# Top-k by sign counts and the last product: half-width counts, x2 summed in PSUM, and a written-out order of work

## The diff under test

- The first two of the five counts of a tile go over one half of the columns each, with other Newton factors. The coefficients of a tile's steps come from one GpSimd instruction, so that each next guess is one instruction after its count.
- Every tile has its own buffer for relu(z), the normalised tile and the result; eight buffers instead of two take the Sign passes' unused output.
- x2 (in its two fp16 parts) and b_out (in three bf16 parts) are added by TensorE into the PSUM bank of the last product; GpSimd's two passes per tile for x2 + b_out go. The scale is applied as ScalarE moves the transposed hidden tile, in two halves, for all tiles; VectorE took part in that before. The last pair's product in two fp16 parts becomes the fp32 product that the other tiles have.
- The last normalisation moves from GpSimd to ScalarE, seven tiles of eight. The first two tiles go through the x2 stage one at a time.
- W_out's ternary form is made earlier on VectorE, in four pieces, and partly on GpSimd.
- The loops over pairs become written-out lists of calls in which up to four tiles are interleaved, and most of TensorE's filler products (`keep_warm`) in this stage go.

```diff
-NEWTON = (1.0, 0.8, 0.6, 0.4)
+NEWTON = (1.7, 0.887, 0.75, 0.39)
+COLUMNS = (slice(0, HID // 2), slice(HID // 2, HID), slice(0, HID), slice(0, HID), slice(0, HID))
+COUNTS = len(NEWTON) + 1
+WARM_FIRST = 10
-WARM_FOUND = (10, 0, 12, 0)
...
-            def newton(i, t):
-                pool.wait_ge(counted[i], t + 1)
-                step(pool.tensor_scalar(ne[:, t:t + 1], signs[:, t, i:i + 1], na[:, t, i:i + 1], nb[:, t, i:i + 1],
-                                        ALU.mult, ALU.add))
-                ins = pool.tensor_tensor(nt[:, t, i + 1:i + 2], nt[:, t, i:i + 1], ne[:, t:t + 1], ALU.add)
...
+            def newton(t, i):
+                n = len(NEWTON)
+                held = plan[:, t, 1 + n:2 + n] if i == 0 else ntb[:, t, i:i + 1]
+                if i > 0:
+                    pool.wait_ge(pool_step, held_at[i, t])
+                pool.wait_ge(counted[i], t + 1)
+                pool.tensor_scalar(nt[:, t, i + 1:i + 2], signs[:, t, i:i + 1], plan[:, t, 1 + i:2 + i], held,
+                                   ALU.mult, ALU.add).then_inc(guess[i + 1], 1)
+                pool.wait_ge(guess[i + 1], t + 1)
+                if i + 1 < n:
+                    pool.tensor_tensor(ntb[:, t, i + 1:i + 2], nt[:, t, i + 1:i + 2], plan[:, t, 2 + n + i:3 + n + i],
+                                       ALU.add).then_inc(pool_step, 1)
...
-            def count(i, t):
+            def count(t, i):
+                at = plan[:, t, 0:1] if i == 0 else nt[:, t, i:i + 1]
                 act.wait_ge(guess[i], t + 1)
-                if len(counts) >= 2:
-                    act.wait_ge(*counts[-2])
+                if len(counts) >= 8:
+                    act.wait_ge(*counts[-8])
                 counts.append((counted[i], t + 1))
-                nc.scalar.activation(junk[len(counts) % 2], zp[:, t % 4, :], ACT.Sign, bias=nt[:, t, i:i + 1],
+                nc.scalar.activation(junk[:, len(counts) % 8, COLUMNS[i]], zp[:, t, COLUMNS[i]], ACT.Sign, bias=at,
                                      accum_out=signs[:, t, i:i + 1]).then_inc(counted[i], 1)
...
+            def move_hT(t, part):
+                act.wait_ge(hT_ready, 2 * t + part + 1)
+                if t >= 2:
+                    act.wait_ge(out_ready, t - 1)
+                half = slice(512 * part, 512 * part + 512)
+                nc.scalar.activation(hT[:, t % 2, half], hidden_banks(t)[:, half], ACT.Copy,
+                                     scale=sfin[:, 0:1]).then_inc(hT_act, 1)
+            def final_hat(t):
+                act.wait_ge(x4_shift, t + 1)
+                nc.scalar.activation(xh[:, t, :], out_bank(t), ACT.Identity, bias=ne2[:, t:t + 1],
+                                     scale=rs2[:, t:t + 1]).then_inc(x4_hat, 1)
...
-            for b in range(B + 2):
-                if b < B:
-                    relu(TPB * b)
-                    relu(TPB * b + 1)
...
+            relu(0)
+            count(0, 0)
+            count(0, 1)
+            evac_x2T(2)
+            relu(1)
...
+            count(6, 4)
+            count(7, 4)
+            final_hat(3)
+            move_hT(5, 0)
...
+            quarter = [slice(n, n + HID // 2) for n in range(0, 2 * HID, HID // 2)]
+            ternary(wfin, tfin, 1, quarter[0])
...
-                step(dve.scalar_tensor_tensor(out=x4[:, t % 2, :], in0=bank(6 + t % 2)[:, 0:D], scalar=sfin[:, 0:1],
-                                              in1=xb2[:, t, :], op0=ALU.mult, op1=ALU.add))
-                step(dve.bn_stats(st2[:, t, :], x4[:, t % 2, :]))
+                step(dve.bn_stats(st2[:, t, :], out_bank(t)))
...
+            def begin_out(t):
...
+                nc.tensor.matmul(out_bank(t), sel3[:, :], bout3[:, :], start=True, stop=False)
+                for part in (x2h, x2l):
+                    for k in range(KD):
+                        nc.tensor.matmul(out_bank(t)[:, P * k:P * k + P], part[:, k, P * t:P * t + P], ident_h[:, :],
+                                         start=False, stop=False, skip_group_check=True)
...
-            keep_warm(36, 7)
-            for b in range(B + 1):
...
-                if b == B:
-                    last_product_split(T - 2)
-                    last_product_split(T - 1)
...
+            keep_warm(WARM_FIRST, 5)
+            sum_found(0)
+            synapse(5)
+            transpose_hidden(0)
+            begin_out(0)
...
+            last_product(6)
+            transpose_hidden(7)
+            begin_out(7)
+            last_product(7)
```

More of the change, by code:

```diff
@@ L211, in build @@
         sfin = sb("sfin", [P, 1])
-        lnbo = r("b_out")
+        bo = r("b_out")
         bs = r("b_syn")
@@ L238, in build @@
         zsum = sb("zsum", [P, T])
[L239 to L243, removed]
+        plan = sb("plan", [P, T, len(PLAN)])
+        nt = sb("nt", [P, T, COUNTS])
+        ntb = sb("ntb", [P, T, len(NEWTON)])
+        signs = sb("signs", [P, T, COUNTS])
         tpos = sb("tpos", [P, T])
         m8 = sb("m8", [P, T, 8])
-        j8 = sb("j8", [P, 8])
-        j8b = sb("j8b", [P, 8])
+        j8, j8b = [yT[:, 0, 8 * T * j:8 * T * j + 8 * T].rearrange("p (t n) -> p t n", t=T) for j in range(2)]
         clear = sb("clear", [P, T])
@@ L362, in build @@
         z_relu = sem("z_relu")
-        guess = [sem(f"guess{i}") for i in range(len(NEWTON) + 1)]
-        counted = [sem(f"counted{i}") for i in range(len(NEWTON) + 1)]
+        guess = [sem(f"guess{i}") for i in range(COUNTS)]
+        counted = [sem(f"counted{i}") for i in range(COUNTS)]
+        tpos_ready = sem("tpos_ready")
         thresh_found = sem("thresh_found")
@@ L416, in _ @@
                     sp.wait_ge(fin_last, 1)
-                sp.dma_start(out[t * P:t * P + P, :], fin[:, t % 2, :]).then_inc(stored[t % 2], 16)
-            for s in stored:
-                sp.wait_ge(s, 16 * T // 2)
+                sp.dma_start(out[t * P:t * P + P, :], fin[:, t, :]).then_inc(stored, 16)
+            sp.wait_ge(stored, 16 * T)
         @block.gpsimd
@@ L440, in _ @@
                 pool.memset(rank8[:, j:j + 1], float(2 * (TOPK - j - 1) - HID))
-            for j, f in enumerate(NEWTON):
-                pool.memset(newton_c[:, j:j + 1], -0.5 * f * STEP)
+            for j, v in enumerate(PLAN):
+                pool.memset(plan_c[:, j:j + 1], v)
             step(pool.memset(sel3[:, :], 0.0))
@@ L498, in _ @@
                 step(pool.tensor_tensor(bs, bs, bsb, ALU.subtract))
-            pool.tensor_scalar(bsyn3[64:96, :], bs[64:96, :], 1.0, 1.0, ALU.mult, ALU.mult).then_inc(bsyn_ready, 1)
+            step(pool.tensor_scalar(bsyn3[64:96, :], bs[64:96, :], 1.0, 1.0, ALU.mult, ALU.mult))
+            pool.wait_ge(tern_ready, 2)
+            pool.wait_ge(ld_fin, 16)
+            pool.tensor_scalar(minus, wfin[:, :, :].rearrange("p a n -> p (a n)"), nth[:, 1:2], 1.0, ALU.is_lt,
+                               ALU.mult).then_inc(tern_low, 1)
+            pool.wait_ge(tern_low, 2)
+            pool.wait_ge(sx_ready, 2)
+            for j in range(2):
+                step(pool.tensor_scalar(bout3[32 * j:32 * j + 32, :], bo[32 * j:32 * j + 32, :], 1.0, 1.0, ALU.mult,
+                                        ALU.mult))
+                step(pool.tensor_scalar(bsb[:, 0:D], bo, 1.0, 1.0, ALU.mult, ALU.mult))
+                step(pool.tensor_tensor(bo, bo, bsb[:, 0:D], ALU.subtract))
+            pool.tensor_scalar(bout3[64:96, :], bo[64:96, :], 1.0, 1.0, ALU.mult, ALU.mult).then_inc(bsyn_ready, 1)
             pool.wait_ge(bsyn_ready, 1)
@@ L534, in ln1 @@
[L534 to L544, removed]
@@ L546, in newton, with x2_split @@
-            def newton(i, t):
-                pool.wait_ge(counted[i], t + 1)
-                step(pool.tensor_scalar(ne[:, t:t + 1], signs[:, t, i:i + 1], na[:, t, i:i + 1], nb[:, t, i:i + 1],
-                                        ALU.mult, ALU.add))
-                ins = pool.tensor_tensor(nt[:, t, i + 1:i + 2], nt[:, t, i:i + 1], ne[:, t:t + 1], ALU.add)
[L552 to L555, removed]
+            def x2_split(t):
+                n = group_tokens(t)
+                pool.wait_ge(x2T_moved, KD * (group(t) + 1))
+                pool.tensor_scalar(x2h[:, :, n], x2f_at(t), 1.0, 1.0, ALU.mult, ALU.mult).then_inc(x2_hi, 1)
@@ new lines, in ln1, with first_guess @@
+            def ln1(t):
+                pool.wait_ge(ln_stats, t + 1 if t < TPB else t + TPB)
+                t = slice(t, t + 1 if t < TPB else t + TPB)
+                rstd(rs1[:, t], ve1[:, t], mv1[:, t, 1], 1.0, 1e-6).then_inc(ln_rstd, 1)
+            held_at = {}
+            def first_guess(t):
+                pool.wait_ge(z_relu, t + 1)
+                pool.tensor_scalar(plan[:, t, :], plan_c[:, :], zsum[:, t:t + 1], 1.0, ALU.mult,
+                                   ALU.mult).then_inc(guess[0], 1)
@@ L556, in newton @@
                     pool.tensor_scalar(tpos[:, t:t + 1], nt[:, t, i + 1:i + 2], -1.0, 0.0, ALU.mult,
-                                       ALU.add).then_inc(guess[i + 1], 1)
```

(315 more changed lines are left out.)

265 lines of the change are left out of this document (66 added, 199 removed).

## What the kernel has to compute

```python
x2 = layernorm(x1 + proj) * ln_gamma + ln_beta          # [1024, 256]
z = x2 @ ternary_quant(W_syn).T + b_syn                 # [1024, 1024]
k = 102                                                 # int(1024 * 0.1)
thresh = top_k(z, k)[-1]                                # per token
hidden = where(z >= thresh, relu(z), 0)
out = hidden @ ternary_quant(W_out).T + b_out           # [1024, 256]
y = x1 + (layernorm(x2 + out) * gamma + beta)
```

## Where the time went without the edit

| | |
|---|---|
| median of 3 runs | 244.16 us (242.34 to 244.40) |
| the profiled execution's own time | 244.44 us |
| its span in the trace | 242.6 us |
| mean granted TensorE clock | 0.961 |
| busy, share of the span | PE 81%, DVE 72%, ACT 62%, POOL 60% |
| the chain that ended last | POOL 31%, PE 29%, DVE 17%, issue 10%, ACT 8% |

### Profiler output for the unedited kernel

The page is one execution under the profiler, slowest core; times in us unless marked ns, Lnnn a source line. Parts: engine busy times, 40 slices in busy tenths (PEclk is TensorE's granted clock), DMA queues, the critical chain, the costliest instruction groups (busy, mean ns, idle before and its releaser), DMA issues.

```text
span 242.6 us, 3898 instructions
## 1 busy us (share of the span) xinstructions
PE 196.8 (81%) x1353; PEld 116.8 (48%) x1353; DVE 174.7 (72%) x333; ACT 151.5 (62%) x234; POOL 146.4 (60%) x264
## 2 busy tenths in 40 slices
PE   5979996978999989889888986976796991878750
PEld 2647664534545456323555633422373770765440
DVE  1478978797676667899973787939387967478853
ACT  3587778888686830694913047489859785783300
POOL 6129666383000075295055147998997998978985
PEclk9999999799999999999999999997999997699995
DMA  6999500000000000000000000000000000000011
GB/s 183 345 373 395 183 1 1 3 0 3 0 3 0 3 3 0 0 0 3 1 0 3 0 0 1 0 0 3 1 1 0 0 3 22 1 23 22 24 43 43
DMA packets 6676, 10.25 MB, mean 42 GB/s; under 512 B 640, under 2 KB 5504, under 8 KB 6528
## 3 DMA queue, kind: packets, MB, share of 16 engines
q1 hardware_dynamic: 6656, 9.99, 11.8%
HBM read 8.94 MB, written 1.05 MB: 41 GB/s over the span
## 4 chain that ended last, share of the span: by engine, by line
POOL 31%; PE 29%; DVE 17%; issue 10%; ACT 8%; DMA 3%; SPq 1%; POOLq 0%; ACTq 0%; DVEq 0%
POOL ne L549 9%; PE banks L1333 5%; DVE gmax L1039 4%; PE banks L1285 4%; DMA xs<-in_x 3%; PE banks L1317 3%; PE banks L1365 3%; POOL rs L429 3%; POOL xb L519 3%; PE banks L1301 3%; POOL nt L551 3%; POOL late L581 2%; DVE early L1058 2%; POOL xb L524 2%; POOL late L570 2%
## 5 line engine op out<-in xcount | busy, mean ns | idle before, releaser
L776 ACT ACTIVATE early<-vaug,nt 128x1024 bf16<-128x1024 f32 x40 | 45.8, 1146 | 16.1 <-POOL nt L551 9.0
L1254 PE MATMUL banks<-ident_h 128*128 128x512 f16 x157 | 39.9, 396 | 2.7 <-DVE ident_h L815 2.7
L671 ACT ACTIVATE probs<-banks,nbound 128x1024 f32<-128x1024 f32 x32 | 34.2, 1114 | 8.4 <-PE banks L1317 8.0
L1597 PE MATMUL banks<-wfin,probs 128*128 128x256 f32 x96 | 23.5, 401 | 4.8 <-ACT probs L784 4.8
L1254 PEld LDWEIGHTS banks<-ident_h 128*128 128x128 f16 x157 | 15.4, 103 | 19.1 <-issue 2.9
L549 POOL TENSOR_SCALAR ne<-signs,na,nb 128x1 f32<-128x1 f32 x32 | 22.5, 702 | 1.5 <-ACT early L776 1.4
L1597 PEld LDWEIGHTS banks<-wfin,probs 128*128 128x128 f32 x96 | 18.9, 202 | 8.0 <-issue 3.8
L1333 PE MATMUL banks<-probs,vaug 128*32 128x256 f32 x256 | 17.1, 385 | 0.2 <-ACT probs L671 0.2
L1285 PE MATMUL banks<-wqkv,xnT 128*128 128x512 f32 x32 | 15.5, 606 | 1.5 <-ACT xnT L637 1.5
L1143 DVE SCALAR_TENSOR_TENSOR w1s<-vaug,tpos 128x1024 f32<-128x1024 f32 x8 | 10.2, 1279 | 7.8 <-POOL tpos L556 7.8
L1317 PE MATMUL banks<-stacks 64*128 64x256 f16 x128 | 12.4, 274 | 3.5 <-DVE early L877 2.0
(11 more groups left out here) (214 smaller groups left out, 492.1 us busy)
## 6 DMA issues: line engine op xcount, KB each, us to landing
row<-in_rows SPq DMA_DIRECT2D x1, 1536.0 KB, 11.3
xs<-in_x SPq DMA_DIRECT2D x4, 256.0 KB, 7.5
w1s<-in_w SPq DMA_DIRECT2D x1, 1024.0 KB, 13.3
w2s<-in_w SPq DMA_DIRECT2D x1, 1024.0 KB, 9.8
wsyn<-in_wsyn_t SPq DMA_DIRECT2D x1, 1024.0 KB, 11.4
wfin<-in_wout_t SPq DMA_DIRECT2D x1, 1024.0 KB, 13.7
out_x<-late SPq DMA_DIRECT2D x8, 128.0 KB, 1.7
wqkv<-in_w_qkv SPq DMA_DIRECT2D x1, 768.0 KB, 7.0
```

What stands on the lines that cost most here:

```text
L671: nc.scalar.activation(probs[:, u % 4, :], pairs[u % 2][:, :], ACT.Exp, bias=nbound[:, 0:1], scale=DH ** -0.5 / QK_SCALE ** 2).then_inc(ex ...
L776: nc.scalar.activation(junk[len(counts) % 2], zp[:, t % 4, :], ACT.Sign, bias=nt[:, t, i:i + 1], accum_out=signs[:, t, i:i + 1]).then_inc( ...
L1254: nc.tensor.matmul(bank(bk), ident_h[:, :], ident_h[:, :].unsqueeze(1).broadcast_to([P, 4, P]), start=True, stop=True)
L1597: ins = nc.tensor.matmul(bank(6 + t % 2)[:, 0:D], hT[:, t % 2, P * f:P * f + P], tfin[:, f, :], start=(f == 0), stop=(f == FT - 1))
```

## Measured

The edit saved 3.0% of the run time.

| | before | changed |
|---|---|---|
| median of four runs each | 243.25 us (241.82 to 244.40) | 235.99 us (234.78 to 236.67) |
| span of the profiled execution | 242.6 us | 234.9 us |
| mean granted TensorE clock | 0.961 | 0.952 |

The ratio is 0.970, 95% interval 0.962 to 0.978: the kernel became 3.0% faster, 7.3 us by the medians and 7.7 us between the two profiled spans.

The account below looks back on a forecast made before the run. The prediction took ScalarE's counts, idle while awaiting GpSimd's guesses, to set the order from first relu to last count. Its sum was 244.2 - 11 (idle) - 2 (earlier relu) + 1 (ternary pieces), about 232 us, between 225 and 241.

Parts of the forecast that it names:

- ScalarE's work stays the same, half-width counts paying for moves and normalisations: First relu to last count: sixteen half-width counts give back 8 us, and ScalarE takes on about as much other work.
- The gain has to come from the idle time, with about 7 us left of 18.4: ScalarE's waits before counts and relus: of 18.4 us idle, some 7 us remain, so 11 us are gained.
- Because of interleaving, a single instruction per guess and freed GpSimd, all three together: First relu to last count: four interleaved tiles, one-instruction guesses and GpSimd without x2 passes leave some 7 us idle.
- The first relu starts 2 us sooner, and the pieces of W_out's ternary form on VectorE cost 1 us: Ahead of the first relu: tile-wise x2 starts it perhaps 2 us earlier; ternary quarters on VectorE may cost 1 us.
- The tail stays at 24.5 us: Last count's start to the end: still 24.5 us; fewer GpSimd passes, but the last tile's steps remain a chain.
- the slower branch, 249 us: Stretch and tail: written order keeps 11 us idle, lower clock adds 6 us in the tail; chance of slower 0.08.

## Afterwards

### Why the prediction was right, and where it missed

The main cause: ScalarE stopped waiting. Between its first relu and its last count it stood idle 16.7 us before the change and 3.4 us after, while its own work in that stretch stayed at 56.7 and 56.5 us. This made the stretch 13.4 us shorter. Ahead of the stretch 6.0 us were lost, most of it (4.0 us) in a new collision between GpSimd and VectorE, so that the kernel went from 243.3 us to 236.0, 7.3 us less (ratio 0.970, 0.962 to 0.978).

- *ScalarE's work stays the same, half-width counts paying for moves and normalisations:* right as a balance, to 0.2 us, though both of its terms were priced at 8 us. With all counts at full width in the changed kernel, that work was 62.8 us and the kernel took 240.35 us instead of 235.99: so the half-width counts saved 6.3 us, and what ScalarE took on was 6.1 us. That both were too high by nearly the same amount is luck.
- *The gain has to come from the idle time, with about 7 us left of 18.4:* right in kind, too small in size. The 18.4 us include a wait of 1.3 us ahead of the first relu; over the stretch itself the idle was 16.7 us, and 3.4 us are left, so the stretch gave 13.4 us where 11 were predicted.
- *Because of interleaving, a single instruction per guess and freed GpSimd, all three together:* freed GpSimd is shown to be needed, interleaving only in part. With sixteen GpSimd passes put back behind the Newton steps the kernel took 243.61 us, with 10.5 us idle in the stretch. Leaving the passes for x2 + b_out out of the kernel before gave 1.8% by itself. With the changed kernel's work in two orders by pairs it took 254.5 and 253.5 us, idle 21.1 and 15.5 us; much of this was at moves of the transposed hidden tile (13.6 and 7.5 us) and lies in how those orders were written, so that the order by pairs as such is not shown to be the reason. The single instruction per guess was not tried alone.
- *The first relu starts 2 us sooner, and the pieces of W_out's ternary form on VectorE cost 1 us:* this is the step that failed. The first relu came 6.0 us later, where the two terms together had it 1 us sooner. The prediction priced VectorE's half of the moved work and not GpSimd's: a comparison over 2,048 columns, 7.19 us long, put where VectorE is the engine everything waits for. One 128x256 product on VectorE took 4.45 us in place of 0.42 beside it. The quantisation behind it, from the scale to its last row, took 9.8 us in place of 7.5. Its first pass still ran beside the comparison (1.37 us in place of 0.48), the rest beside GpSimd's new passes for the parts of b_out. These two are 4.0 and 2.3 us; another 0.6 us were there already at the maximum ahead of them, and what follows the quantisation is 0.9 us shorter, about the 1 us of the two predicted terms. With the comparison on VectorE instead (1.29 us) the kernel took 231.75 us, ratio 0.952 (0.945 to 0.958), the product 0.41 us again and the quantisation 9.0 us. So the comparison on GpSimd is shown as the cause of the 4.0 us; that the 1.5 us left in the quantisation come from the passes over b_out is not shown.
- *The tail stays at 24.5 us:* right, 24.2 us. Its clock did not fall (0.96 from the last count to the end, 0.90 before the change), so the slower branch, 249 us, with doubled products did not come about: the fp32 products took 400 ns on average, as before.

The measured 236.0 us lies 4 us above the forecast of 232 because two misses partly cancel: 7.0 us too few ahead of the stretch, 2.4 us too little credit for the stretch itself. With the comparison on VectorE, 231.75 us, the forecast is met to 0.3 us, and that is luck too: there the stretch gave 13.2 us instead of 11, while from the maximum to the first relu it was still 1.2 us longer than in the kernel before (32.9 us against 31.6), not 1 us shorter.

The Trainium skill, in "SBUF — State Buffer", section "SBUF: two separate sides", says that VectorE and GpSimd share a pair of ports as an exclusive lock, which the first to start holds for its whole instruction, where VectorE's instruction runs in a two-port mode, or has two SBUF inputs while GpSimd's reads SBUF. The trace fits that the first product, with two SBUF inputs, was blocked: GpSimd's comparison started at 113.33 us and VectorE's product at 113.76. It doesn't agree on the end: the first product was done at 118.21 us and the second, equal one then took 0.43 us, while GpSimd's instruction is listed to 120.52 us (spans on GpSimd are rough). It seems to work the other way too: in the kernel before, VectorE's ternary pass and a GpSimd instruction of a Newton step, the shortest of which take 0.33 us, ended within 0.2 us of each other, as these two timelines show:

```profile
153.37 2.70 DVE L921 SCALAR_TENSOR_TENSOR wfin<-wfin,th,w1s 128x2048 f32<-128x2048 f32 x1
```

```profile
153.90 2.38 POOL L549 TENSOR_SCALAR ne<-signs,na,nb 128x1 f32<-128x1 f32 x1
```

The Trainium skill, in "GPSIMD Engine Reference", section "4.1 Engine selection", says of elementwise work on GpSimd that "1-input is roughly line-rate". Here the comparison took 7.19 us on GpSimd, where a multiplication by 1 was part of it, and 1.29 us on VectorE; no run had it on GpSimd without VectorE at work beside it, so how much of the 7.19 us is the collision stays open.

### What to carry to other kernels

When a stage alternates between two engines, add up the working engine's own time and its idle time over the stage: where the work cannot shrink, the gain is the idle time, and the helper engine's other load decides how much of it can go (sixteen small passes put back on GpSimd cost 7.4 us of a stretch of 59.9). Before moving a pass to an engine with time to spare, look at what VectorE does at that very moment; a pass on GpSimd can hold up a short VectorE instruction on the path (here 4.45 us instead of 0.42), and TensorE, idle meanwhile, came back here at a lower clock (0.66). Price both halves of work that is split over two engines.

### What was not expected of the hardware

A 128x256 VectorE instruction with two SBUF inputs took 4.45 us beside a GpSimd comparison, ten times its 0.42 us. An instruction with one tensor input was held up too: the first 128x512 pass of the quantisation, begun 1.1 us before that comparison's listed end, took 1.37 us instead of 0.48.

TensorE, idle for 5.58 us around that product and the steps up to the first quantised columns, was granted a mean clock of 0.66 in the 9.9 us from the scale to the end of the quantisation, between its two levels of 1.2 and 2.4 GHz; with the comparison on VectorE instead it stood idle for 0.67 us there and the clock was 1.00.

A Sign pass with a row sum took 1.15 us at 1,024 columns and 0.73 us at 512, so that half the columns cost 63% of the time.
